# GpSimd begins the low parts of the first two experts' weights after VectorE's normalised tiles

## The chip, the cores and the metric

The kernel runs on one core of a Trainium2 chip. The metric is the device time of one execution in microseconds (us), lower is better. The kernel before was timed three times: 683.33, 684.13 and 688.29 us, median 684.13.

## What is computed

One perceiver block on `x` of shape (2, 256, 256), in float32:

```python
x = x + xattn(layernorm(x), ctx, ctx, wq, wk, wv, wo, mask)   # 16 heads, 4096 context rows
x = x + attn(layernorm(x), Wq, bq, Wk, bk, Wv, bv)            # groups of 16 rows
x = x + ffn(layernorm(x), gate_w, gate_up_w, down_w)          # 8 experts, top 2

# ffn: every expert is computed, two are picked per token
gate_up = einsum('nd,edh->enh', x_flat, gate_up_w)
hidden = silu(gate_up[..., :F]) * gate_up[..., F:]            # F = 512
expert_out = einsum('enf,efd->end', hidden, down_w)
```

## The kernel before

**Tiling.** The 512 tokens are T = 4 tiles of 128 partitions, two to a batch (TB = 2). The cross attention is a long loop over 256 steps (scores on TensorE, exponentials on ScalarE, the mask on GpSimd at L658, maxima on VectorE). It ends near 499 us of the span. Batch 1's queries are the later half of that loop, so batch 0 reaches its self attention while the loop still runs, and batch 1 only behind it.

**The hand-over.** Behind the loop come, each depending on the one before:

1. batch 0: `norm_batch(2, 0)` on VectorE (two `norm_tile` instructions at L971: subtract the mean, times rstd, 128x256 float32, read from `xs`), transposes on TensorE (`turn_second(0)`, L1309), the split of the transposed tiles (ScalarE L789, VectorE L1159);
2. `normalise()` on VectorE (L1095, then two tensor_tensor at L1098, whose inputs `O` and `norm` and output `o_sum` all lie in SBUF), `turn_attn` on TensorE (L1495), `copy_aT` on ScalarE (L801) and the output projection of batch 1, `project_attn(1)` (L1504, 8 float32 matmuls);
3. batch 1: `add_attention`, statistics, `norm_batch(3, 1)` (L971), `turn_first(1)` (L1309), a copy (ScalarE L881), `self_project(1, m)` (L1515, 16 float32 matmuls), self attention, `norm_batch(4, 1)` (L971), `turn_second(1)`, the split again;
4. `up_half(1, f)`, the router (`gate_logits(1)` L1563, then small VectorE operations L1234 to L1261), then the loop over experts 1 to 7 on TensorE (`up`, `down`, through `product`, L1328 to L1330).

TensorE's own queue orders these: `fold_o(PAIRS - 1)` (L1460), `turn_second(0)`, `turn_attn()`, `project_attn(1)`, `gate_logits(0)`, `up_half(0, 0)`, `up_half(0, 1)`, `turn_first(1)`, `self_project(1, 0)` and so on.

**Weights in two parts.** Each product of the experts is three float32r matmuls of high and low parts. ScalarE writes the high part (L862, L870), GpSimd the low one by a subtraction of two SBUF tensors: `low_up` (L703, 128x2048) and `low_down` (L709, 128x1024). Their semaphores `up_split` and `down_split` release TensorE's `up_half`/`up` and `down`, and SP's next weight loads (L563, L565).

**GpSimd's queue behind its last mask step** is, before the change: `rstds(2)`, `low_up(0, 0)`, `rstds(3)`, `low_up(0, 1)`, `rstds(4)`, `low_down(0, 0)`, `low_down(0, 1)`, then the loop. `rstds(n)` (L587) waits for a variance and computes the rstd that releases `norm_batch(n, b)`, so VectorE's tiles and the next low part are both released by the same instruction or right behind it.

Of the kernel before, what the change touches and what calls it, by code (L numbers as in the profile page):

```python
# [32 lines left out]
T = B * Q // P  # L33
# [150 lines left out]
def perceiver_block(nc, x, ctx_in, mask_q, mask_k, wq, wk, wv, wo, sq, bq, sk, bk, sv, bv, gate_w, up_w, down_w, out):  # L184
# [4 lines left out]
    with ExitStack() as ctx:  # L189
# [3 lines left out]
        def sem(name):  # L193
            return ctx.enter_context(nc.semaphore(name))
# [111 lines left out]
        TB = T // B  # L306
# [43 lines left out]
        var_ready, rstd_ready, xn_ready = (sem(n) for n in ("var_ready", "rstd_ready", "xn_ready"))  # L350
# [39 lines left out]
        def tiles_of(b):  # L390

            return slice(b * TB, (b + 1) * TB)
# [181 lines left out]
        def _(pool):  # L574
# [9 lines left out]
            def rstds(n, tiles):  # L584

                pool.wait_ge(var_ready, n + 1)
                pool.tensor_tensor(rstd[:, tiles], var_eps[:, tiles], neg_half[:, tiles],  # L587
                                   ALU.pow).then_inc(rstd_ready, 1)
# [111 lines left out]
            def low_up(base, e):  # L700

                pool.wait_ge(up_high_ready, base + (e + 1))
                pool.tensor_tensor(up_low[:, e % 2], up_sb[:, e % 2], up_high[:, e % 2].bitcast(F32),  # L703
                                   ALU.subtract).then_inc(up_split, 1)

            def low_down(base, e):

                pool.wait_ge(down_high_ready, base + (e + 1))
                pool.tensor_tensor(down_low[:, e % 2], down_sb[:, e % 2], down_high[:, e % 2].bitcast(F32),  # L709
                                   ALU.subtract).then_inc(down_split, 1)  # L710

            rstds(2, tiles_of(0))
            low_up(0, 0)
            rstds(3, tiles_of(1))
            low_up(0, 1)
            rstds(4, tiles_of(1))
            for e in range(2):
                low_down(0, e)
            with pool.Fori(0, NE // 2 - 1) as i:
# [1019 lines left out]
```

## Time and profile before

| | us |
|---|---|
| three timed runs | 683.33, 684.13, 688.29 |
| median | 684.13 |
| profiled execution, device time | 682.41 |
| its span (first to last instruction) | 680.6 |
| TensorE busy | 646.5 (95%) |
| VectorE busy | 472.0 (69%) |
| ScalarE busy | 429.0 (63%) |
| GpSimd busy | 435.0 (64%) |

The table gives shares of the whole span. TensorE is nearly always busy over the whole, but the hand-over from 500 to 563 us is another stage: there the chain of waits runs from engine to engine, and it is read from the timelines. Names: PE is TensorE, DVE VectorE, ACT ScalarE, POOL GpSimd.

### The profile page before, as it was taken

Reading aid. Unit: us, or ns where it says so; the run is one execution under the profiler, and the core shown is the slowest. Engines: PE = TensorE matmul, PEld = TensorE weight load, DVE = VectorE, ACT = ScalarE, POOL = GpSimd, SP = SyncE. Lnnn points to the kernel's source line nnn. Section 1 sums busy time; section 2 is a strip of 40 time slices with the busy share of each in tenths; the row PEclk is TensorE's granted clock in tenths of the full one; section 3 lists DMA queues with packets and bytes.
Section 4 is the critical chain, followed back from the end, with each engine's and each line's share of the span. In section 5 each row is a group of like instructions: output and inputs, shape, how many; then the busy total and the mean of one; then the engine's idle time right before and its main releaser. Section 6 shows DMA issues by size and latency. Waiting matters only on the chain.

```text
span 680.6 us, 14448 instructions
## 1 busy us (share of the span) xinstructions
PE 646.5 (95%) x5702; PEld 431.5 (63%) x5702; DVE 472.0 (69%) x816; ACT 429.0 (63%) x772; POOL 435.0 (64%) x252
## 2 busy tenths in 40 slices
PE   5999899999999999999999999998966699999998
PEld 4888777455555555555555555554645597888888
DVE  5454388888888888888899989986254554444443
ACT  4656343687888788887888887777551354444431
POOL 5455363788988898889888988888553115444410
PEclk9999899899999999999999999999987879999999
DMA  8789978544555455547974996220210103222000
GB/s 321 266 285 303 306 220 218 124 70 87 93 92 77 86 93 92 77 84 110 175 164 80 158 134 85 48 64 1 63 63 0 65 30 107 101 99 95 0 0 32
DMA packets 35119, 77.69 MB, mean 114 GB/s; under 512 B 7153, under 2 KB 17906, under 8 KB 30834
## 3 DMA queue, kind: packets, MB, share of 16 engines
q1 hardware_dynamic: 35058, 76.85, 48.6%
q8 instruction: 42, 0.69, 0.5%
q14 instruction: 19, 0.16, 0.1%
HBM read 55.32 MB, written 21.50 MB: 113 GB/s over the span
## 4 chain that ended last, share of the span: by engine, by line
PE 83%; DVE 4%; DMA 4%; ACT 3%; POOL 2%; SPq 2%; issue 1%; DVEq 0%; POOLq 0%; ACTq 0%
PE ps_v L1450 20%; PE ring L1433 15%; PE ps_a L1391 9%; PE ring L1420 6%; PE ring L1328 4%; PE ring L1329 4%; PE ring L1330 4%; PE ps_a L1328 3%; PE ps_a L1329 3%; PE ps_a L1330 3%; DMA ctx_raw<-ctx_in 3%; PE ps_v L1328 2%; PE ps_v L1330 2%; PE ps_v L1329 2%; PE ps_a L1515 1%
## 5 line engine op out<-in xcount | busy, mean ns | idle before, releaser
L1032 DVE CUSTOM_DVE_ANT_0 xnT<-ps_a,mask_bias 128x1024 bf16<-128x1024 f32 x256 | 310.5, 1222 | 50.7 <-PE ps_a L1391 47.6
L658 POOL TENSOR_TENSOR probs_main<-probs_main,mask_int 128x1024 int32<-128x1024 int32 x110 | 259.6, 2378 | 47.9 <-ACT probs_main L818 47.0
L818 ACT ACTIVATE probs_main<-ring 128x512 f32<-128x512 f32 x424 | 229.2, 596 | 58.0 <-PE ring L1433 48.1
L1391 PE MATMUL ps_a<-kst_late,qst 50*128 50x512 f32 x400 | 142.7, 448 | 0.0
L1433 PE MATMUL ring<-qst,kst_late 50*128 50x256 f32 x782 | 142.6, 304 | 0.0
L1433 PEld LDWEIGHTS ring<-qst,kst_late 50*128 50x128 f32 x782 | 103.0, 185 | 57.7 <-ACT probs_main L818 25.7
L1450 PE MATMUL ps_v<-probs_main,V 128*17 128x256 f32 x1760 | 136.8, 386 | 1.9 <-POOL probs_main L658 1.9
L709 POOL TENSOR_TENSOR down_low<-V,down_high 128x1024 fp32r<-128x1024 f32 x8 | 19.2, 2402 | 75.1 <-ACT down_high L870 75.1
L603 POOL TENSOR_TENSOR ctx_low<-ctx_raw,ctx_high 128x1024 fp32r<-128x1024 f32 x14 | 33.9, 2419 | 46.4 <-ACT ctx_high L737 46.2
L1391 PEld LDWEIGHTS ps_a<-kst_late,qst 50*128 50x128 f32 x400 | 58.4, 185 | 1.9 <-issue 1.1
L1420 PE MATMUL ring<-mask_turned,ident_bf 64*64 64x512 bf16 x494 | 54.2, 402 | 0.9 <-ACT probs_main L818 0.5
L1450 PEld LDWEIGHTS ps_v<-probs_main,V 128*17 128x17 f32 x1760 | 30.7, 95 | 33.6 <-POOL probs_main L658 2.9
L1420 PEld LDWEIGHTS ring<-mask_turned,ident_bf 64*64 64x64 bf16 x494 | 14.8, 103 | 52.8 <-ACT probs_main L818 44.8
L658 POOL TENSOR_TENSOR xn<-xn,mask_int 128x1024 int32<-128x1024 int32 x18 | 42.8, 2376 | 7.0 <-ACT xn L818 6.9
L818 ACT ACTIVATE xn<-ring 128x512 f32<-128x512 f32 x71 | 38.8, 596 | 10.4 <-PE ring L1433 8.7
L1328 PE MATMUL ps_a<-xnT_high,up_high 128*128 128x512 f32 (+1 forms) x100 | 39.3, 393 | 2.9 <-DVE hid_low L1270 1.4
L1433 PE MATMUL ring<-qst,kst_first 50*128 50x256 f32 x208 | 38.5, 309 | 0.8 <-ACT qst L827 0.6
L1391 PE MATMUL ps_a<-kst_first,qst 50*128 50x512 f32 x112 | 39.0, 456 | 0.0
L1329 PE MATMUL ps_a<-xnT_low,up_high 128*128 128x512 f32 (+1 forms) x100 | 38.8, 388 | 0.0
L1330 PE MATMUL ps_a<-xnT_high,up_low 128*128 128x512 f32 (+1 forms) x100 | 38.7, 387 | 0.0
L1433 PEld LDWEIGHTS ring<-qst,kst_first 50*128 50x128 f32 x208 | 27.6, 187 | 16.3 <-ACT probs_main L818 6.1
L1328 PE MATMUL ring<-ctx_high,w_high 128*128 128x512 f32 x64 | 27.9, 437 | 10.3 <-DVE ctx_low L988 7.4
(233 smaller groups left out, 1179.3 us busy)
## 6 DMA issues: line engine op xcount, KB each, us to landing
kst_late<-k_parts SPq DMA_DIRECT2D x150, 128.0 KB, 4.6
k_parts<-kp_main SPq DMA_DIRECT2D x20, 512.0 KB, 4.5
ctx_raw<-ctx_in SPq DMA_DIRECT2D x16, 512.0 KB, 5.8
V<-up_w SPq DMA_DIRECT2D x8, 1024.0 KB, 4.9
k_parts<-kp_odd SPq DMA_DIRECT2D x12, 512.0 KB, 3.9
kst_first<-k_parts SPq DMA_DIRECT2D x42, 128.0 KB, 4.2
V<-down_w SPq DMA_DIRECT2D x8, 512.0 KB, 3.9
o_rows<-w_q SPq DMA_DIRECT2D x12, 256.0 KB, 2.3
```

The costliest lines, as they stand in the source:

```text
L603: pool.tensor_tensor(ctx_low[:, c % 2], ctx_raw[:, c % 2], ctx_high[:, c % 2].bitcast(F32), ALU.subtract).then_inc(ctx_split, 1)
L658: pool.tensor_tensor(tile.bitcast(I32), tile.bitcast(I32), keep, ALU.mult).then_inc(pool_masked, 1)
L709: pool.tensor_tensor(down_low[:, e % 2], down_sb[:, e % 2], down_high[:, e % 2].bitcast(F32), ALU.subtract).then_inc(down_split, 1)
L818: act.activation(probs(g)[:, c * 512:(c + 1) * 512], RING_BANK[ring_slot(TURN["scores", g, c])], ACT.Exp).then_inc(ring_done, 1)
L1032: dve.tensor_tensor_reduce(unused[:, a % 2 * 1024:(a % 2 + 1) * 1024], ps_a[:, a % 2, :], mask_bias[:, t, keys * 1024:(keys + 1) * 1024], ...
L1328: pe.matmul(out, high, to_high, start=start, stop=False)
L1329: pe.matmul(out, high, to_low, start=False, stop=False)
L1330: return pe.matmul(out, low, to_high, start=False, stop=stop)
L1391: ins = pe.matmul(ps_a[:, a % 2, c * 512:(c + 1) * 512], qst[base:base + ROWS, slot, t * P:(t + 1) * P], kst(half)[base:base + ROWS, at:at ...
L1420: pe.matmul(bank[GROUP_ROWS * h:GROUP_ROWS * (h + 1), :], ident_bf[rows, rows], bias[rows, h * 512:(h + 1) * 512], start=True, stop=False, ...
L1433: ins = pe.matmul(bank[:, k * Q:(k + 1) * Q], kst(half)[base:base + ROWS, key:key + P], qst[base:base + ROWS, slot, :], start=not masked, ...
L1450: ins = pe.matmul(ps_v[32 * k:32 * k + D + 1, side * Q:(side + 1) * Q], V[:, n, u * UT + k, :], probs(g)[:, k * Q:(k + 1) * Q], start=(u = ...
```

## The change

Three waits are added to GpSimd's queue. `xn_ready` counts the tiles that `norm_tile` has written: 4 at the start, then 2 for each `norm_batch`. So `T + 2 * TB` = 8 is reached when both tiles of `norm_batch(2, 0)` are written, 10 with `norm_batch(3, 1)`, 12 with `norm_batch(4, 1)`. Nothing else is edited.

```diff
             rstds(2, tiles_of(0))
+            pool.wait_ge(xn_ready, T + 2 * TB)
             low_up(0, 0)
             rstds(3, tiles_of(1))
+            pool.wait_ge(xn_ready, T + 3 * TB)
             low_up(0, 1)
             rstds(4, tiles_of(1))
+            pool.wait_ge(xn_ready, T + 4 * TB)
             for e in range(2):
                 low_down(0, e)
```

## Rows read from the trace of the kernel before

**Rows 1.** Chain of waits that ended last, 513 to 540 us: start us, us, what

```profile
513.18 4.94 DVE xn L971 x2
...
537.53 2.76 DVE xn L971 x2
```

**Rows 2.** Timeline of GpSimd: start us, us, engine, line, operation, idle before and releaser

```profile
499.43 4.50 POOL L703 TENSOR_TENSOR up_low<-V,up_high 128x2048 fp32r<-128x2048 f32 x1
...
513.11 4.53 POOL L703 TENSOR_TENSOR up_low<-V,up_high 128x2048 fp32r<-128x2048 f32 x1
...
537.47 2.34 POOL L709 TENSOR_TENSOR down_low<-V,down_high 128x1024 fp32r<-128x1024 f32 x1
558.58 2.45 POOL L709 TENSOR_TENSOR down_low<-V,down_high 128x1024 fp32r<-128x1024 f32 x1 [18.77 <-ACT down_high L870]
```

**Rows 3.** Timeline of VectorE, the normalised tiles, four at the start of the kernel first

```profile
13.35 1.38 DVE L971 TENSOR_SCALAR xn<-xs,mean_var,rstd 128x256 f32<-128x256 f32 x4 [1.15 <-POOL rstd L587]
...
499.50 4.90 DVE L971 TENSOR_SCALAR mask_bias<-xs,mean_var,rstd 128x256 f32<-128x256 f32 x2 [0.81 <-POOL rstd L587]
504.32 0.24 DVE L1095 RECIPROCAL norm<-O 128x16 f32<-128x16 f32 x1
504.59 0.50 DVE L1098 TENSOR_TENSOR o_sum<-O,norm 128x128 f32<-128x128 f32 x2
```

**Rows 4.** The same in a stretch that ends in the first tile: its own record

```profile
499.50 4.58 DVE L971 TENSOR_SCALAR mask_bias<-xs,mean_var,rstd 128x256 f32<-128x256 f32 x1 [0.81 <-POOL rstd L587]
```

**Rows 5.** Timeline of VectorE, two router operations of one size, both inputs in SBUF

```profile
558.55 0.19 DVE L1260 TENSOR_TENSOR lg<-lg 128x32 f32<-128x32 f32 x1
558.78 2.32 DVE L1261 TENSOR_TENSOR wgt<-lg,tk 128x32 f32<-128x32 f32 x1
```

**Rows 6.** Timeline of TensorE, transposes and projections within the attention loop and behind it

```profile
471.56 0.66 PE L1309 MATMUL ps_a<-ident,mask_bias 128*128 128x128 f32 x4
...
475.79 1.99 PE L1515 MATMUL ps_a<-xnT,V 128*128 128x256 f32 x8
...
500.06 1.06 PE L1460 MATMUL ring<-fold,w_q 128*128 128x17 f32 x8 [0.72 <-ACT w_q L834]
...
505.36 0.63 PE L1495 MATMUL ring<-ident,o_sum 128*128 128x128 f32 x2
506.62 3.75 PE L1504 MATMUL ps_a<-w_o,V 128*128 128x256 f32 x8 [0.63 <-ACT V L801]
...
514.21 0.28 PE L1330 MATMUL ring<-xnT_high,up_low 128*128 128x256 f32 x1
518.17 1.12 PE L1309 MATMUL ps_a<-ident,xn 128*128 128x128 f32 x4 [3.68 <-DVE xn L971]
520.06 5.95 PE L1515 MATMUL ps_a<-xnT,V 128*128 128x256 f32 x16 [0.78 <-ACT xnT L881]
...
540.34 1.12 PE L1309 MATMUL ps_a<-ident,xn 128*128 128x128 f32 x4 [4.19 <-DVE xn L971]
...
563.45 0.50 PE L1328 MATMUL ps_a<-xnT_high,up_high 128*128 128x512 f32 x1 [1.45 <-DVE hid_low L1270]
```

**Rows 7.** Timeline of ScalarE: the last copy into O, and copy_aT

```profile
501.16 0.23 ACT L841 ACTIVATE O<-ring 128x68 f32<-128x68 f32 x1 [1.16 <-PE ring L1460]
...
506.10 0.38 ACT L801 ACTIVATE V<-ring 128x256 f32<-128x256 f32 x1
```

**Rows 8.** TensorE by stretches: from:to us, length, busy (instructions), granted clock, DMA share, GB/s

```profile
504.00:504.50 0.50, 0.05 (x1) 0.67 0.00 0
...
517.50:518.00 0.50, 0.00 (x0) 0.82 0.00 0
...
536.00:536.50 0.50, 0.14 (x2) 1.00 0.05 16
...
538.00:538.50 0.50, 0.00 (x0) 0.80 0.00 0
...
564.00:680.00 116.00, 113.97 (x683) 1.00 0.18 60
```

## The prediction

> **What bounds the kernel now.** I read the page's shares first (TensorE is busy 95% of the span), then the chain of waits. Over most of the span the chain is TensorE's own work. Behind the attention loop it leaves TensorE, and among its longest pieces there are VectorE's normalised tiles, 4.94 and 2.76 us for two [rows 1], with a third pair of 4.90 ahead of them [rows 3]. The work in such a piece is small. At the start of the kernel four of these tiles took 1.38 us together [rows 3], so two cost about 0.72 (0.40 for one alone, 0.32 more for the next). I looked next at what GpSimd did at the same moments. A tile that began at 499.50 ended 4.58 later, beside a subtraction of GpSimd that began at 499.43 and took 4.50 [rows 2, 4]. The same holds for the pairs at 513.18 (GpSimd from 513.11, 4.53) and at 537.53 (GpSimd from 537.47, 2.34) [rows 1, 2]. Three times GpSimd began 0.06 to 0.07 us ahead, and the two tiles' excess over 0.72 was 4.18, 4.22 and 2.04: nearly the length of GpSimd's instruction each time. VectorE did not slow down in proportion; it stood until GpSimd was nearly done.
>
> How long it stands: the first tile ended at 504.08, so its 0.40 of work began at 503.68, 4.25 after GpSimd's start [rows 2, 4].
>
> Behind all this TensorE is busy 113.97 of the 116 us from 564 to 680 [rows 8], so what the hand-over gains or loses arrives at the end nearly whole.
>
> **The change, part by part.** It removes nothing. It makes each low part begin after two tiles that take 0.72, instead of 0.07 before them. The three waits themselves are semaphore waits on a queue that has nothing urgent; I cost them at nothing, below.
>
> *Batch 0, norm_batch(2, 0).* The tiles end at 499.50 + 0.72 = 500.22 instead of 504.40 [rows 3]. TensorE is not there yet: the fold (L1460) ends at 501.12 [rows 6]. Then it transposes, 0.66 us at full clock [rows 6], until 501.8. But the path goes on through normalise(), and this is what is late next. O is complete at 501.39 [rows 7], the reciprocal takes 0.24 [rows 3], so L1098 is ready at about 501.7. GpSimd's low_up, now from about 500.28, is then running. Does it hold L1098 as it held L971? It is another kind of instruction, a tensor_tensor with both inputs in SBUF. The nearest row is L1261, such a one too: 2.32 us where its neighbour of the same size took 0.19, beside GpSimd's low_down from 558.58, 2.45 long [rows 2, 5]. So I take L1098 as held, until 500.28 + 4.25 = 504.53, and done 0.50 later at 505.03; before, it ended at 505.09 [rows 3]. The 4.2 us won in front are lost again. What remains is small: L1495 no longer queues behind the transposes. Before it ended at 505.99, 0.90 after L1098 [rows 3, 6]. Now a last transpose of about 0.42 at half clock plus 0.07 to start ends at 505.52. copy_aT follows 0.11 later as before [rows 6, 7], so L1504 begins **0.4** earlier. Bounds: if L1098 is held to the end of GpSimd's record, 0.2; if it is not held at all, the rival below.
>
> The Trainium skill speaks against this part of the change (SBUF — State Buffer, "Who interferes with whom"): a VectorE instruction with two SBUF inputs blocks fully against a GpSimd instruction that reads SBUF, whoever started first keeping the shared ports. L1261 agrees with its 2.32 us. By the page's wording, "for the whole instruction", L1098 would be done at 505.3 and the whole sum would be 8.4 instead of 8.6.
>
> *Batch 1, norm_batch(3, 1).* Its tiles begin at 513.18 - 0.4 = 512.8 and end at 513.5. TensorE is still in up_half(0, 1), whose last matmul ended at 514.49 [rows 6], now 514.1. turn_first(1) then starts at once, where before it started at 518.17 after 3.68 of idling [rows 6]: **3.7** won, which with the 0.4 makes 4.1 (the other 0.5 of 4.2 is lost behind TensorE's own work).
>
> This takes away the idle stretch in which the clock fell. Before, TensorE stood from 514.49 and its granted clock dropped from full (2.4 GHz) to half (1.2 GHz) inside 517.5 to 518.0 [rows 8]. The transposes took 1.12 and the 16 projections of L1515 5.95 us; at full clock four transposes take 0.66 and 8 projections 1.99, 16 of them some 3.9 [rows 6]. With only the short ScalarE copy between (0.77 from transposes to L1515 in these rows), I take the clock as staying full: **0.5 + 2.0 = 2.5** more. Bounds: nothing of it, if the clock falls anyway; and if all 16 run at half clock (8 of L1504 took 3.75 there, so 7.5 [rows 6]), a loss of 1.5.
>
> *Batch 1, norm_batch(4, 1).* 2.76 becomes 0.72: **2.0** won. TensorE had stood 4.19 there [rows 6] and still stands 2.2. Transposes, split, up_half(1, 0) and gate_logits(1) follow in one chain and take as long as before; low_down(0, 0) now runs beside VectorE instructions that read PSUM and at most one SBUF tensor (L1172, L1159). Bounds on the clock: it fell inside 538.0 to 538.5, some 2 after TensorE's last work near 536.14 [rows 8], and 2.2 of standing is as long. I take it as falling again, gain nothing; if it stayed full, the 12 matmuls and the transposes behind would be worth up to 2.5. If it fell later than before against the work, up to 1.3 is lost (TensorE has 1.45 of slack before 563.45 [rows 6]).
>
> *What is moved past, and its cover.* low_up(0, 0) ends 0.85 later (504.78), and up_half(0, 0), which needs it, stands behind L1504, which ended at 510.37 [rows 6] and now ends at 510.0: cover 5 us. low_up(0, 1) ends at 518.1; expert 1 needs it behind turn_second(1), at 531.7 (540.34 - 8.6) and later, so the cover is over 13 us. low_down(0, 0) ends near 534 instead of 539.8. rstds(3) and rstds(4), behind the waits on GpSimd's queue, wait for variances that come just ahead of the tiles at 513.18 and 537.53 anyway. SP's two next loads wait for up_split and down_split; the first goes 0.9 later, the second earlier, and ScalarE reads the slots again only behind the high part that released the second low_down at 558.58 [rows 2]. If this cover were gone, each us of lateness of low_up would cost one. L1261's own 2.32 us stays: its collision comes from the second low_down, which the waits do not order against it.
>
> **The sum** against the profiled execution: 0.4 + 3.7 + 2.5 + 2.0 = 8.6, so its span 680.6 becomes 672.0, its device time 682.41 becomes 673.8. The median shown is 1.7 above the profiled execution: 684.1 - 8.6 = **675.5**.
>
> **Rivals.**
>
> *A, the clock gains once more (0.25).* Batch 0's standing of TensorE is now from 501.8 to about 504.95, against 501.12 to 504.4 before, when the clock fell inside 504.0 to 504.5 [rows 8]. If it stays full, L1504's 8 matmuls take the 1.99 of 8 of the same form in L1515 instead of 3.75 [rows 6], which with an estimated 0.4 on their neighbours makes 2.2; at the third place up to 2.5. One of the two gives a gain near 11, time 673; both 13.3, 670.8.
>
> *B, L1098 is not held (0.07).* Then attention's transposes are done near 502.7, L1504 starts 3.3 instead of 0.4 earlier and probably at full clock (1.76 more): gain 13.3, time 671. The row of L1261 speaks against it.
>
> *C, the clock falls in batch 1 too (0.13).* Then only 0.4 + 3.7 + 2.0 = 6.1 is won, time 678.0, or 679.5 with all of L1515 at half clock. Against it: TensorE works through from before 511 to the copy.
>
> *D, no gain (0.07).* The tiles are short, but the stretch from 540 to 563 is set by something other than them, so that only the first part arrives and gain stays under 4: time 680 to 684. Against it: at the end of the stretch TensorE waits for VectorE's hid_low [rows 6], the last link of a chain that by the code starts at the transposes, and the stretch's first waits are all for the tiles.
>
> *E, slower (0.03).* The held-back low_up(0, 0) is late. It sits ahead of up_half(0, 0), which sits ahead of turn_first(1) on TensorE's queue, and it holds L1098. If it began 9 us later than I say (at 509 instead of 500.3), L1098 would end near 514 and cost those 9, more than all gains: 685 or more. That is the point from which it decides; the count 8 is reached with the second tile, so I see no reason for it.
>
> **How the numbers follow.** The forecast holds 0.45: 675.5, with its own small bounds 674 to 677. The range takes A and B on one side (671) and C on the other (678.8); outside are D, E and the ends of C and A. A measurement of this kernel can tell about 1% from no change, 6.84 us here. Faster by more than that: the forecast, A and B and a part of C, 0.82. Within: the rest of C, and D, 0.15. Slower: 0.03.
>
> **What would show it.** Right: L971 in twos of about 0.7 at all three places, and low_up beginning within 0.1 of their end; L1098's first instruction stretched to about 3 us; no idle before turn_first(1); L1515 near 3.9 at a granted clock of 1.00. Wrong: L1098 still 0.50 for both at 501.7 (B); L1515 at 5.9 (C); tiles still at 4.6, which would make my reading of the collision false.

## The result and the profile after

| | before | after |
|---|---|---|
| median of 19 runs each, us | 686.61 | 678.74 |
| ratio, 95% interval | | 0.9887 (0.9863 to 0.9910) |
| profiled execution: device time, span, us | 682.41, 680.6 | 684.14, 682.4 |
| hand-over, first tile of `norm_batch(2, 0)` to expert 1's first product behind `hid_low`, us | 63.95 | 56.39 |

The change makes the kernel 1.13% faster (0.90 to 1.37); the medians are 7.9 us apart. The median 678.74 lies just inside the forecast range (671.0 to 678.8), well above the forecast of 675.5.

The profiled execution of after is a long one, and its span can't be set against that of before: TensorE lost its clock far ahead of the change, in the attention loop. TensorE by stretches there (columns as in [rows 8]), first of the changed kernel:

```profile
140.00:145.00 5.00, 5.00 (x36) 0.50 0.01 0
145.00:150.00 5.00, 5.00 (x39) 0.50 0.00 0
```

and of the kernel before:

```profile
140.00:145.00 5.00, 5.00 (x60) 1.00 0.01 3
```

At half clock 36 matmuls are done where 60 were. Over the first 495 us the mean granted clock was 0.97 against 0.99 before, and I put it down to that that the first tile of `norm_batch(2, 0)` came at 508.85 instead of 499.50. So I compare the hand-over, from that tile on, within each profile. Lines of the changed kernel behind L719 are 3 higher: L974 is the old L971, L1101 the old L1098, L1312 the old L1309, L1507 the old L1504, L1566 the old L1563, L1518 the old L1515, L1331 the old L1328. Timeline of VectorE after:

```profile
508.85 0.73 DVE L974 TENSOR_SCALAR mask_bias<-xs,mean_var,rstd 128x256 f32<-128x256 f32 x2 [0.82 <-POOL rstd L587]
510.77 0.25 DVE L1098 RECIPROCAL norm<-O 128x16 f32<-128x16 f32 x1 [1.19 <-ACT O L844]
511.06 3.46 DVE L1101 TENSOR_TENSOR o_sum<-O,norm 128x128 f32<-128x128 f32 x2
...
522.18 0.73 DVE L974 TENSOR_SCALAR xn<-xs,mean_var,rstd 128x256 f32<-128x256 f32 x2 [0.74 <-POOL rstd L587]
...
542.07 0.73 DVE L974 TENSOR_SCALAR xn<-xs,mean_var,rstd 128x256 f32<-128x256 f32 x2 [0.82 <-POOL rstd L587]
```

All three pairs take 0.73 us, where [rows 3] had 4.90 and [rows 1] 4.94 and 2.76. And L1101 takes 3.46 for what took 0.50 [rows 3]. Timeline of GpSimd after:

```profile
509.66 4.50 POOL L703 TENSOR_TENSOR up_low<-V,up_high 128x2048 fp32r<-128x2048 f32 x1 [0.85 <-DVE mask_bias L974]
...
523.00 4.55 POOL L703 TENSOR_TENSOR up_low<-V,up_high 128x2048 fp32r<-128x2048 f32 x1 [0.85 <-DVE xn L974]
...
542.88 2.35 POOL L709 TENSOR_TENSOR down_low<-V,down_high 128x1024 fp32r<-128x1024 f32 x1 [0.85 <-DVE xn L974]
```

Each low part now begins 0.08 to 0.09 after its pair and takes as long as in [rows 2]. The first one lasts until 514.16, and L1101, which began under it, ends at 514.52. Timeline of TensorE after:

```profile
510.32 0.63 PE L1312 MATMUL ps_a<-ident,mask_bias 128*128 128x128 f32 x4
514.37 0.69 PE L1498 MATMUL ring<-ident,o_sum 128*128 128x128 f32 x2 [3.42 <-DVE o_sum L1101]
515.62 3.75 PE L1507 MATMUL ps_a<-w_o,V 128*128 128x256 f32 x8 [0.56 <-ACT V L804]
519.16 1.72 PE L1566 MATMUL ps_a<-w_g,xnT 128*128 128x8 f32 x8
520.73 0.56 PE L1331 MATMUL ring<-xnT_high,up_high 128*128 128x256 f32 x1
...
524.50 0.41 PE L1333 MATMUL ring<-xnT_high,up_low 128*128 128x256 f32 x1
...
525.47 0.60 PE L1312 MATMUL ps_a<-ident,xn 128*128 128x128 f32 x4
526.85 3.69 PE L1518 MATMUL ps_a<-xnT,V 128*128 128x256 f32 x16 [0.78 <-ACT xnT L884]
...
542.86 0.66 PE L1312 MATMUL ps_a<-ident,xn 128*128 128x128 f32 x4 [2.18 <-DVE xn L974]
...
565.24 0.50 PE L1331 MATMUL ps_a<-xnT_high,up_high 128*128 128x512 f32 x1 [1.76 <-DVE hid_low L1273]
```

The wait in front of batch 0's transposes is gone and stands again, 3.42 us long, in front of attention's (L1498). `turn_first(1)` (525.47) has no wait at all. Where the 7.56 us of the hand-over come from, step by step, each from the start of one row to the start of the next in [rows 3, 6] and above:

| step | before | after | won |
|---|---|---|---|
| first tile to `project_attn(1)` | 7.12 | 6.77 | 0.35 |
| `project_attn(1)` to `turn_first(1)` | 11.55 | 9.85 | 1.70 |
| `turn_first(1)` to `self_project(1, 0)` | 1.89 | 1.38 | 0.51 |
| `self_project(1, 0)` to the first tile of `norm_batch(4, 1)` | 17.47 | 15.22 | 2.25 |
| that tile to `turn_second(1)` | 2.81 | 0.79 | 2.02 |
| `turn_second(1)` to expert 1's product | 23.11 | 22.38 | 0.73 |

(before: tiles at 499.50 and 537.53.) The second step is the odd one: the two tiles were 4.2 shorter and only 1.70 came of it. TensorE by stretches after shows where the rest went:

```profile
512.00:514.00 2.00, 0.00 (x0) 0.50 0.00 0
...
522.00:524.00 2.00, 2.00 (x11) 0.50 0.00 0
524.00:526.00 2.00, 2.00 (x15) 0.81 0.00 0
526.00:528.00 2.00, 1.22 (x6) 1.00 0.00 0
```

The clock was at half behind the fold in both profiles, but after the change it came back only inside 524 to 526, 15 to 17 us behind the first tile. In the profile of before it was back 11.5 us behind the first tile (TensorE there, by stretches, then the rows that go with them):

```profile
510.00:510.50 0.50, 0.50 (x4) 0.50 0.00 0
...
511.00:511.50 0.50, 0.50 (x6) 1.00 0.00 0
```

```profile
510.17 1.36 PE L1563 MATMUL ps_a<-w_g,xnT 128*128 128x8 f32 x8
511.38 0.36 PE L1328 MATMUL ring<-xnT_high,up_high 128*128 128x256 f32 x1
511.58 0.28 PE L1329 MATMUL ring<-xnT_low,up_high 128*128 128x256 f32 x1
```

So the 24 matmuls of `up_half(0, 0)` and `up_half(0, 1)` started 0.12 apart (0.28 each) before; after, 18 of them started 0.21 apart (0.41 each). That accounts for the step: 3.68 of standing were won, as forecast, and 1.99 of it was lost again, 1.63 in these matmuls (3.11 before, 4.74 after) and 0.36 in `gate_logits(0)` (1.21 before, 1.57 after, start to start).

### The profile page after: what moved, and what is told of

It reads as the page before. It is cut to its first block, busy times and chain, and to the rows that moved or that the text cites. A ratio compares the mean times of both kernels' runs of the same rounds, so it can differ in the third digit from the quotient of the medians.

```text
span 682.4 us, 14451 instructions
## 1 busy us (share of the span) xinstructions
PE 654.3 (96%) x5702; PEld 435.2 (64%) x5702; DVE 465.0 (68%) x816; ACT 429.4 (63%) x772; POOL 435.4 (64%) x252
## 4 chain that ended last, share of the span: by engine, by line
PE 82%; issue 4%; POOL 4%; DMA 4%; DVE 2%; ACT 2%; SPq 2%; DVEq 0%; POOLq 0%; ACTq 0%
PE ps_v L1453 20%; PE ring L1436 16%; PE ps_a L1394 10%; PE ring L1423 6%; PE ring L1331 4%; PE ring L1333 4%; PE ring L1332 4%; PE ps_a L1331 3%; PE ps_a L1332 3%; PE ps_a L1333 3%; DMA ctx_raw<-ctx_in 3%; PE ps_v L1331 2%; PE ps_v L1333 2%; PE ps_v L1332 2%; POOL probs_main L658 1%
## 5 line engine op out<-in xcount | busy, mean ns | idle before, releaser
L1394 PE MATMUL ps_a<-kst_late,qst 50*128 50x512 f32 x400 | 148.7, 464 | 0.0
L1436 PE MATMUL ring<-qst,kst_late 50*128 50x256 f32 x782 | 146.1, 310 | 0.0
L1436 PEld LDWEIGHTS ring<-qst,kst_late 50*128 50x128 f32 x782 | 105.7, 189 | 59.8 <-ACT probs_main L821 26.9
L1453 PE MATMUL ps_v<-probs_main,V 128*17 128x256 f32 x1760 | 139.9, 394 | 1.9 <-POOL probs_main L658 1.9
L1394 PEld LDWEIGHTS ps_a<-kst_late,qst 50*128 50x128 f32 x400 | 61.0, 193 | 2.0 <-issue 1.1
L1331 PE MATMUL ps_a<-xnT_high,up_high 128*128 128x512 f32 (+1 forms) x100 | 38.8, 388 | 3.3 <-DVE hid_low L1273 1.8
L1436 PE MATMUL ring<-qst,kst_first 50*128 50x256 f32 x208 | 41.0, 326 | 0.6 <-ACT qst L830 0.6
L1436 PEld LDWEIGHTS ring<-qst,kst_first 50*128 50x128 f32 x208 | 29.9, 202 | 16.3 <-ACT probs_main L821 6.4
L703 POOL TENSOR_TENSOR up_low<-V,up_high 128x2048 fp32r<-128x2048 f32 x8 | 36.8, 4596 | 1.7 <-DVE xn L974 0.8
```

The costliest lines, as they stand in the source:

```text
L1331: pe.matmul(out, high, to_high, start=start, stop=False)
L1394: ins = pe.matmul(ps_a[:, a % 2, c * 512:(c + 1) * 512], qst[base:base + ROWS, slot, t * P:(t + 1) * P], kst(half)[base:base + ROWS, at:at ...
L1436: ins = pe.matmul(bank[:, k * Q:(k + 1) * Q], kst(half)[base:base + ROWS, key:key + P], qst[base:base + ROWS, slot, :], start=not masked, ...
L1453: ins = pe.matmul(ps_v[32 * k:32 * k + D + 1, side * Q:(side + 1) * Q], V[:, n, u * UT + k, :], probs(g)[:, k * Q:(k + 1) * Q], start=(u = ...
```

## The experiments

Hand-over means the same stretch in each. Theory P: a VectorE instruction of the two kinds seen stands until GpSimd's subtraction is nearly done. Theory C: the rest of the differences is TensorE's clock, whose half stretch lies differently against the work in each execution.

**Each wait alone.** The diffs are the change with two of its three lines left out. The first wait:

> Only the first wait (low_up(0, 0) behind norm_batch(2, 0)). Measured in the profile as the hand-over: from the first tile of norm_batch(2, 0) to the first matmul of the loop that waits for expert 1's hid_low, 63.95 us in the kernel before. Theory P (a VectorE tile stands while a GpSimd subtraction runs, and so does L1098): the first pair takes 0.73, L1098's pair some 3.5, and the hand-over shrinks by 0.4 at one clock, up to 2.2 more if TensorE keeps its full clock. Pairs two and three stay at 4.9 and 2.75. Rival Q (L1098 is not held): L1098's pair takes 0.50 and the hand-over shrinks by 3.3 or more.

Timeline of VectorE:

```profile
509.22 0.74 DVE L972 TENSOR_SCALAR mask_bias<-xs,mean_var,rstd 128x256 f32<-128x256 f32 x2 [0.81 <-POOL rstd L587]
...
522.55 4.95 DVE L972 TENSOR_SCALAR xn<-xs,mean_var,rstd 128x256 f32<-128x256 f32 x2 [0.73 <-POOL rstd L587]
```

and of TensorE:

```profile
515.99 3.75 PE L1505 MATMUL ps_a<-w_o,V 128*128 128x256 f32 x8 [0.56 <-ACT V L802]
...
528.99 5.22 PE L1516 MATMUL ps_a<-xnT,V 128*128 128x256 f32 x16 [0.78 <-ACT xnT L882]
```

`project_attn(1)` starts 6.77 behind the first tile, as in the full change: 0.35 won, no more. The hand-over was 61.93, so another 1.7 came behind that, with no step of the program changed there; I put it down to where the clock stood (L1516 took 5.22 instead of 5.95). The time is 1.0001 of before (0.9971 to 1.0032): the first wait gains nothing that can be measured.

The second wait:

> Only the second wait (low_up(0, 1) behind norm_batch(3, 1)). P: the second pair takes 0.73 instead of 4.93, no idle before turn_first(1), 3.7 won there; L1515's 16 matmuls near 3.9 instead of 5.95 with the transposes 0.5 shorter, if the clock theory holds (the idle stretch was what lost the clock): hand-over 63.95 - 6.2 = 57.7. If the clock falls anyway, 60.2. Time 0.9% or 0.5% below before.

```profile
521.85 0.60 PE L1310 MATMUL ps_a<-ident,xn 128*128 128x128 f32 x4
523.23 3.69 PE L1516 MATMUL ps_a<-xnT,V 128*128 128x256 f32 x16 [0.78 <-ACT xnT L882]
```

No idle before the transposes, 16 projections in 3.69 at full clock: both halves of that step are right. The hand-over was 59.03, 4.9 won instead of 6.2, and the missing part is the same as in the full change: `gate_logits(0)` took 1.72 instead of 1.36, and 13 of the 24 matmuls of `up_half` ran at half clock. This is also the plainest sign that the late return of the clock is not made by the edit: up to GpSimd's wait at the second pair this program is that of before, its second pair came 13.69 behind the first (13.68 before), and still `gate_logits(0)`, ahead of it, ran at half clock to its end. Time 0.9924 (0.9878 to 0.9970). By the hand-over this one wait is the greater part of the change (4.92 of 7.56); in the time, its interval reaches from 0.3% to 1.2%.

The third wait:

> Only the third wait (low_down(0, 0) behind norm_batch(4, 1)). P: the third pair takes 0.73 instead of 2.75, hand-over 61.9; the transposes behind it at full clock (0.66) or half (1.12) by chance, which moves it by up to 2.5. Rival D (the stretch from there to expert 1 is set by something else): the pair is short and the hand-over stays at 63.9.

```profile
537.09 0.73 DVE L972 TENSOR_SCALAR xn<-xs,mean_var,rstd 128x256 f32<-128x256 f32 x2 [0.81 <-POOL rstd L587]
```

Hand-over 61.95, exactly 2.00 won with the transposes at half clock as before: what is won there reaches expert 1, and the rival that something else sets that stretch falls. In the time, 1.0011 (0.9970 to 1.0052), it is not to be seen; 2 us are 0.3%, less than the interval.

**GpSimd's instruction cut in pieces, no waits.**

```diff
+            def low_up_pieces(e):
+                pool.wait_ge(up_high_ready, e + 1)
+                for a in range(KIN):
+                    for h in range(2):
+                        cols = slice(h * F, (h + 1) * F)
+                        ins = pool.tensor_tensor(up_low[:, e, a, cols], up_sb[:, e, a, cols],
+                                                 up_high[:, e, a, cols].bitcast(F32), ALU.subtract)
+                ins.then_inc(up_split, 1)
-            low_up(0, 0)
+            low_up_pieces(0)
-            low_up(0, 1)
+            low_up_pieces(1)
```

> The kernel before, no waits, with the two early low_up cut into four subtractions of 128x512 each, about 1.1 us apiece. P, with the standing ending at each GpSimd instruction's end: the first tile waits for one piece only, and the second tile for at most one more, so the first and second pairs take 1.8 to 3.0 us instead of 4.9, and the hand-over shrinks by 0 to 0.4 at the first place and 1.9 to 3.1 at the second. Rival S (VectorE is slowed as long as the whole low part lasts, by shared bandwidth or by the order of the queues): both pairs stay near 4.9.

Timeline of GpSimd, then of VectorE:

```profile
502.92 5.08 POOL L712 TENSOR_TENSOR up_low<-V,up_high 128x512 fp32r<-128x512 f32 x4
```

```profile
502.99 2.62 DVE L981 TENSOR_SCALAR mask_bias<-xs,mean_var,rstd 128x256 f32<-128x256 f32 x2 [0.82 <-POOL rstd L587]
505.53 0.24 DVE L1105 RECIPROCAL norm<-O 128x16 f32<-128x16 f32 x1
505.80 2.35 DVE L1108 TENSOR_TENSOR o_sum<-O,norm 128x128 f32<-128x128 f32 x2
```

A piece takes 5.08 / 4 = 1.27. The pair takes 2.62 and the next one (at 515.81) 2.65, within the 1.8 to 3.0 that P expected: each tile waits for one piece (their own records are 1.35 each), and GpSimd begins its next piece before VectorE's tile is done. The reciprocal between them keeps its 0.24 [rows 3], the tensor_tensor behind it is held for the two pieces that are left. That VectorE is slowed for the whole length of the low part is refuted. The hand-over was 58.11, 5.84 less, where 1.9 to 3.5 were expected: the expectation had left out that the 16 projections would run at full clock (3.69, as in the full change). The time was 0.9930 (0.9906 to 0.9955) of before: cutting the instruction, with no wait at all, gives about 60% of the change's gain (0.45 to 0.94% against 1.13%).

**The changed kernel again,** twice, for its spread.

> The changed kernel as it is, a second time, for the spread of its hand-over (56.39 us in the first profile). Theory P: the three pairs take 0.73 and L1098's pair 3.4 to 3.6 again. Clock theory C (the stretch in which the granted clock is half falls differently against the work from one execution to the next): the hand-over comes out anywhere between 52 and 58 with L1507, L1566 and the 24 matmuls of up_half at either clock, and the times follow the mean granted clock of each execution, about 4 us for each 0.01. Rival F (the half clock behind the fold is a fixed property of the changed order): the same 56.4 within 0.5.

> The changed kernel a third time, beside best_b: 0.987 to 0.991 of before; its hand-over between 53 and 58 with L1098's pair at 3.4 to 3.6.

The hand-overs were 55.94 and 53.65, beside 56.39; the times 0.9893 (0.9852 to 0.9933) and 0.9893 (0.9857 to 0.9930), as at first. The three pairs were 0.73 or 0.74 in both. The shortest of the three had `project_attn(1)` at half clock too, but the clock was back earlier (TensorE, last run):

```profile
510.26 3.75 PE L1507 MATMUL ps_a<-w_o,V 128*128 128x256 f32 x8 [0.56 <-ACT V L804]
513.80 1.01 PE L1566 MATMUL ps_a<-w_g,xnT 128*128 128x8 f32 x8
517.63 0.63 PE L1312 MATMUL ps_a<-ident,xn 128*128 128x128 f32 x4
```

7.37 from `project_attn(1)` to `turn_first(1)` where the first profile had 9.85 and the second 9.57, with no difference in the program. So a part of 2.5 us at this one place is the clock's, and rival F of that expectation falls. Over the 19 executions of the changed kernel in the first measurement, time and mean granted clock go together (correlation -0.91; 4.1 us for each 0.01, from a straight line through them). I take that as a sign and no more, since a longer standing of any kind changes both.

**GpSimd behind normalise() too.**

```diff
-            pool.wait_ge(xn_ready, T + 2 * TB)
+            pool.wait_ge(attn_ready, Q // P)
             low_up(0, 0)
```

> The changed kernel, but low_up(0, 0) waits for normalise()'s two tensor_tensor (attn_ready 2) instead of the tiles ahead of them. P: L1098's pair takes 0.50, project_attn(1) starts 2.9 us earlier against the first tile than in the changed kernel (3.9 instead of 6.8), and TensorE has no stretch of 3 us without work, so the clock should stay full through L1507 and up_half: hand-over 50 to 53.5 us, time 0.976 to 0.983 of before. Bound: low_up(0, 0) ends at about 7.3 after the first tile and may hold up_half(0, 0) by up to 0.5. Rival Q (L1098's 3.46 us has another cause than GpSimd's subtraction): its pair stays at 3.5 and the hand-over at 56.4.

Timeline of VectorE, then of TensorE:

```profile
503.01 0.49 DVE L1101 TENSOR_TENSOR o_sum<-O,norm 128x128 f32<-128x128 f32 x2
```

```profile
504.46 1.97 PE L1507 MATMUL ps_a<-w_o,V 128*128 128x256 f32 x8 [0.56 <-ACT V L804]
...
508.17 0.39 PE L1331 MATMUL ring<-xnT_high,up_high 128*128 128x256 f32 x1 [0.96 <-POOL up_low L703]
```

L1101 is back at 0.49, so what stretched it to 3.46 was GpSimd's subtraction beside it. `project_attn(1)` starts 3.65 behind the first tile (500.81) instead of 6.77, at full clock, and the hand-over is 50.35, as expected. The price shows in the last row: `up_half(0, 0)` waits 0.96 for the low part that now comes later, more than the 0.5 I allowed. The time is 0.9876 (0.9837 to 0.9916), not the 0.976 to 0.983 expected; its interval overlaps that of the changed kernel, so the gain over the change is open. The profiled execution was the fastest of six (670.07, median 677.06), so the full clock in it, and with it the hand-over of 50.35, is not what most executions had.

**The second low_down behind the router too.** On top of the last edit (`wgt_ready` is a new semaphore that the write of `wgt` raises; VectorE waits for it there too, where it waited for its own counter):

```diff
-            for e in range(2):
-                low_down(0, e)
+            low_down(0, 0)
+            pool.wait_ge(wgt_ready, 1)
+            low_down(0, 1)
```

> The kernel attn, and low_down(0, 1) waits until VectorE has written the experts' weights (wgt). P: the tensor_tensor that writes wgt takes 0.19 instead of 2.32, so expert 1's first product begins 2.1 earlier, of which TensorE can use what it stood idle there, 1.5 to 1.8: hand-over 48.5 to 52, time 0.973 to 0.981 of before. Rival G (the second low_down and low_up(2) behind it are needed at once): the later start, 0.4, is passed on and the gain is under 1.

> The kernel best once more, beside the changed kernel on the same chip, to tell whether it is faster than the change. By the profiles its hand-over is 49.9 us against 56.4 and 55.9 of the changed kernel. If that difference arrives at the end, its time is 0.977 to 0.983 of before and 4 to 7 us below the changed kernel's. Rival: what is won in the hand-over is lost to the clock elsewhere, and it stands within 2 us of the changed kernel.

Timeline of VectorE, first of the two:

```profile
547.72 0.22 DVE L1266 TENSOR_TENSOR wgt<-lg,tk 128x32 f32<-128x32 f32 x1
549.75 0.70 DVE L1275 TENSOR_TENSOR ps_a<-V,ps_a 128x512 f32<-128x512 f32 x1 [1.81 <-ACT V L927]
```

The write of `wgt` takes 0.22 instead of 2.32 [rows 5]. But VectorE then waits 1.81 for ScalarE's silu, which stands behind ScalarE's copies of the next weights' high parts. Only 0.5 is won against the last kernel (hand-over 49.86), where I expected 1.5: a stall whose end is also another engine's end is worth only the difference. The second profile had 52.16, with `project_attn(1)` at half clock again, though TensorE had no long standing ahead of it. Times 0.9853 (0.9804 to 0.9903), where 0.973 to 0.981 was expected, and 0.9810 (0.9751 to 0.9868), medians 674.89 and 675.42, both 4.2 below the changed kernel on the same chip. Both times the intervals overlap that of the changed kernel, so that it beats the change is likely but not settled.

**Work put where TensorE stood idle.** On the full change:

```diff
             turn_second(0)
+            for _ in range(11):
+                pe.matmul(BANK[7][:, 0:E], ident[:], w_o[:, 0, :], start=True, stop=True)
             turn_attn()
```

> The changed kernel with 11 matmuls more on TensorE between turn_second(0) and turn_attn, into a bank that nobody reads, some 2.8 us of work where it stood idle for 3.4. They compute nothing that is used. C (the clock fell because TensorE stood idle there, and not for the sake of the order): the granted clock stays at 1.00 through L1507 (2.0 instead of 3.75) and the 24 matmuls of up_half (3.0 instead of 4.9): hand-over 52 to 54, time 0.982 to 0.986. Rival F: the clock falls all the same, hand-over 56 or more.

```profile
501.12 4.91 PE L1634 MATMUL ps_v<-w_o,ident 128*128 128x256 f32 x22
505.87 0.38 PE L1498 MATMUL ring<-ident,o_sum 128*128 128x128 f32 x2
506.82 1.96 PE L1507 MATMUL ps_a<-w_o,V 128*128 128x256 f32 x8 [0.57 <-ACT V L804]
```

I had the length wrong: the added work took 4.91 and not 2.8. The trace shows two records for each float32 call (22 for the 11 here; the x8 of `project_attn(1)` are four calls), so a price per record has to be counted twice. `project_attn(1)` starts 7.64 behind the first tile (499.18), 0.87 later than in the changed kernel. And yet the hand-over is 53.29, below the 56.39, 55.94 and 53.65 of the three profiles without it, since the 8 records of `project_attn(1)` took 1.96 instead of 3.75. Time 0.9851 (0.9804 to 0.9897), median 674.89 beside 679.10 for the changed kernel on that chip; the intervals overlap.

That the standing in front of attention's transposes is what takes the clock is not shown by this. The profiled execution was the fastest of six (671.38). In the second profile of the changed kernel the clock fell while the transposes ahead of the standing still ran, and in the second profile of the kernel best it fell in the same transposes with no long standing behind them. TensorE, first of the changed kernel's second profile, then of best's second:

```profile
505.10:507.10 2.00, 1.45 (x12) 0.92 0.00 0
506.56 0.91 PE L1312 MATMUL ps_a<-ident,mask_bias 128*128 128x128 f32 x4
```

```profile
505.20:507.20 2.00, 1.47 (x12) 0.91 0.00 0
506.64 0.92 PE L1316 MATMUL ps_a<-ident,mask_bias 128*128 128x128 f32 x4
507.72 0.69 PE L1502 MATMUL ring<-ident,o_sum 128*128 128x128 f32 x2 [0.17 <-DVE o_sum L1103]
```

Over all twelve profiles, `project_attn(1)` ran at half clock in each of the seven with over 3 us of standing close ahead of it. Of the five without, it was at full clock in three (attn, the first of best, this one) and at half in two. Keeping TensorE at work there may help; how much, and how often, is open.

## Why the prediction was right and wrong

- **What bounds it, and why the tiles were long: right.** The pairs went to 0.73 at all three places (0.72 expected), and the pieces show that VectorE stands until each GpSimd instruction is nearly done (in the pieces too, 0.40 of work is left at 0.25 before the end of GpSimd's record). That both a tensor_scalar and a tensor_tensor of two SBUF inputs stand was shown; that a reciprocal with one input does not was shown beside it. VectorE instructions with one input in PSUM did not stand either: beside `low_down(0, 0)` three of L1175 took 1.09, where they took 1.08 with GpSimd idle. By the Trainium skill (SBUF — State Buffer, "Who interferes with whom") it is ports that the two engines share; the runs show the standing and its length, not the ports.
- **Batch 0, "won in front and lost again": right.** 0.35 measured, 0.4 expected; the first wait alone leaves the time at 1.0001. L1101 stood as L1261 had let expect, and freeing it moved `project_attn(1)` by 3.1 us.
- **Batch 1, norm_batch(3, 1), 3.7 of idling won: mis-sized, and this is the step that failed.** I wrote that `up_half(0, 1)`, "whose last matmul ended at 514.49", would end at 514.1 now: I moved TensorE's work by 0.4 as if it would keep its length and the clock's return would move with it. The 3.68 of standing did go, but the clock came back 15 to 17 us behind the first tile instead of 11.5, and `gate_logits(0)` and 18 of the 24 matmuls ran at half clock, 1.99 longer. The term, with the 0.4, was 4.1; it measured 0.35 + 1.70 = 2.05. In a later profile of the same program the second step won 4.18 instead of 1.70, and the second wait alone lost the same way. So the term was right for one phase of the clock and taken for all. Why the clock comes back early in one execution and late in another stays open. I had priced the clock at L1504 and L1515, whose rows stood at both levels, and left out the 24 matmuls between them, which stood in [rows 6] at one level only; the trace of before has their shape at half clock too, 0.41 each from 543.25 on.
- **The clock kept through L1515, 2.5: right,** 0.51 + 2.25 = 2.76. In all nine profiles with no standing in front of `turn_first(1)` the 16 took 3.69, in the three with one (before, the first wait alone, the third alone) 5.22 to 5.97.
- **Batch 1, norm_batch(4, 1), 2.0 and no clock gain: right,** 2.02; behind it 0.73 more, since the transposes still ran at full clock (0.66) before it fell. My bounds were -1.3 to 2.5.
- **Covers: right.** No wait for a low part appears in the hand-over of the changed kernel; in the kernel attn, which holds the first one 2.0 us longer, one of 0.96 does.
- **The sum:** 8.6 forecast, 7.56 in the profile, 7.9 between the medians. It came this close because two misses cancelled in part: the terms missed by -2.05 and +1.0, and the second of these (0.26 in the clock through L1515, 0.73 behind `turn_second(1)`) was not forecast.
- **The absolute time:** 678.7 against 675.5, 3.2 off. Of these, 2.5 come from the starting point: I subtracted from the median of three runs, 684.13, and the kernel before stands at 686.61 over 19. The rest is the smaller gain. A range around an absolute time must also hold the uncertainty of the time it starts from; mine gave it nothing, and held by less than 0.1 us, which is luck.
- **The chances:** the outcome, faster by over 1%, had 0.82; with 1.13% it lies near the border (the interval begins at 0.90%), between my forecast and rival C, and by another mechanism than C's: the clock was lost ahead of `turn_first(1)`, not behind it.

## What to carry to other kernels

When an elementwise VectorE instruction takes many times its length from elsewhere in the trace, look at what GpSimd runs at its start: order GpSimd's long instruction behind the short ones, or cut it in pieces. Then look at the next VectorE instruction of such a kind, because the standing moves to it; and where a stall ends, look who else ends at the same moment. A gain on a chain that runs through TensorE has to be priced at both levels of its clock for every matmul in it, also for those that the trace shows at only one.

## What the runs showed that I had not expected

- The same program at the same place took 9.85 and 7.37 us from `project_attn(1)` to `turn_first(1)` in two executions, by the clock alone.
- With 4.91 us of unused matmuls in an idle stretch of 3.4 the hand-over was 53.29 in the one profile, below the 53.65 to 56.39 of the three without.
- In two profiles the clock fell while TensorE was transposing, so its fall at this place does not need the long standing that follows.
- Of the VectorE instructions that stand, one got through at the end of each piece of 1.27 us, so that the pieces alone, with no wait, brought 0.7%.
